# A two-layer graph network: the constant of the cross-graph blocks moved into the small-part buffer, and one exponential turned by TensorE in place of a second one

## The chip, the cores and the metric

One NeuronCore of one Trainium2 chip runs the kernel. The metric is the device time in microseconds (us) of one execution. PE is TensorE, which multiplies matrices and writes PSUM; DVE is VectorE; ACT is ScalarE; POOL is GpSimd; SP is the engine whose queue issues the transfers. They run side by side and wait for each other by semaphores.

## The reference, cut to what matters

128 graphs of 64 nodes with 384 features pass through two graph networks, each followed by a residual and a layer norm. The change is in the second network alone, which has two layers:

```python
u = jnp.einsum('bid,bjd->bij', h, h) / temper
a = jax.nn.softmax(u, axis=-1)
delta = a * adjacency_matrix
attn = delta / (jnp.sum(delta, axis=-1, keepdims=True) + 1e-10)
hl = h @ wl.T + b_l
hs = h @ ws.T + b_s
hr = h @ wr.T + b_r
ctx = einsum('bij,bjd->bid', attn * upper, hl) + diag_a[..., None] * hs + einsum('bij,bjd->bid', attn * lower, hr)
o = (ctx - mean) / jnp.sqrt(var + LN_EPS) * g + beta      # then relu
```

The scores u are symmetric: u[i,j] is u[j,i].

## The kernel before, in words

Two graphs share a tile of 128 rows, four tiles make a group, and the 16 groups go through the second network in pairs: 8 passes of a loop, each with four blocks k = 0 to 3, which are (layer 0, group 0), (layer 0, group 1), (layer 1, group 0), (layer 1, group 1). There are 32 blocks. A tile's 128x128 scores hold the two graphs' own 64x64 blocks on the diagonal and two cross-graph blocks, which must count as nothing in the softmax.

Each number is split in a high part and a small remainder, both of type fp32r, and a product is taken as three matmuls. Every engine runs a list of instructions written out by hand, and each works one block ahead on the scores. In block k, in order:

- PE (`body` of the tensor block): `project` tile 0 UPPER (9 matmuls, L988), then `shift` (L979), then the other projections; ahead of the last two of them `head` transposes the next block's input (L943; for layer 0 also the adjacency, L934); then `score_parts` for the next block (L955, L959), `combine` of tile 0 (L1000), `scores` for the next block (L967, L970), and `combine` of tiles 1 to 3.
- DVE: `add_bias` takes every projection out of its PSUM bank (L1271), with `finish` of the block before (L1323, in layer 1 also L1331) among them, `mask_exp` (L1280), `split_t` (L1242, L1244), the norm statistics of a finished group (L1344 to L1350, blocks 0 and 1 only), `maxima` (L1252 to L1259) for the next block, and `statistics` (L1296 to L1312).
- ACT: high parts (`split_r` L1072, `split_t` L1043, `split_p` L1078), the copy of the small score part (`copy_hlo` L1049), the row sums (L1058) and the exponentials (L1066).
- POOL: the remainders (`split_r` L1147, `split_p` L1160), the diagonal (L1156), square roots and the masks of a new group (L1139).

The PE's projections, combinations and transposes share six PSUM banks (`core_bank`), and a bank comes free when DVE has read it. So PE can be at most six results ahead of DVE. The scores have two banks of their own (`core_u`); in each, two tiles of 128 high columns and 128 small-part columns.

Before the change the scores get to two sets of exponentials in this way. `score_parts` begins each `core_u` bank with a matmul of the identity with a 512-column constant `cross` (-2^100 in the cross-graph blocks). ACT copies the small part to HLO, and `scores` adds it and its transpose. DVE takes the row maxima (MX), negates them (NM), scales them (NT), and multiplies the identity by them (SH, four instructions). ACT makes exp(u - row maximum) with row sums Z into E. Then PE adds, by ones x SH, the negated maximum of each column to the scores, and ACT overwrites E with the exponential of that: the transpose of what it had. DVE and POOL multiply that by the masks.

SP loads a group's x when DVE's `finish` has used the old one (`x_free`).

Of the kernel before, what the change touches and what calls it, by code (L numbers as in the profile page):

```python
# [94 lines left out]
class Core:  # L95
# [3 lines left out]
    def __init__(self, nc, ctx, next_weights):  # L99
# [13 lines left out]
        self.ubank = [ctx.enter_context(nc.psum_tensor(f"core_u{i}", [P, 512], F32)) for i in range(PAIR)]  # L113
# [684 lines left out]
def network1(nc, core, x, adj, b_upper, b_self, b_lower, ln_w, ln_b, out):  # L798
# [28 lines left out]
    with ctx:  # L827
        def sb(name, shape, dt=F32):
            return ctx.enter_context(nc.sbuf_tensor("n1_" + name, shape, dt))

        def sem(name):
            return ctx.enter_context(nc.semaphore("n1_" + name))

        ident, W, X, O, A, bank, ubank = core.ident, core.W, core.X, core.O, core.A, core.bank, core.ubank
        identr, ones = sb("identr", [P, P], F32R), sb("ones", [P, P], F32R)
        cross = sb("cross", [P, BT, 2, P], F32R)
# [28 lines left out]
        ht_hi, u_parts, hlo_done, u_full, u_shifted, z_done = (  # L865
            sem(n) for n in ("ht_hi", "u_parts", "hlo_done", "u_full", "u_shifted", "z_done"))
        shift_ready, e_done, em_done, es_done, dg_done, p_hi, p_lo = (
            sem(n) for n in ("shift_ready", "e_done", "em_done", "es_done", "dg_done", "p_hi", "p_lo"))
# [3 lines left out]
        mx_done, nm_done, bias_ready, den_done = (sem(n) for n in ("mx_done", "nm_done", "bias_ready", "den_done"))  # L872
# [560 lines left out]
```

## Time and profile before

| | us |
|---|---|
| median of three runs | 1926.35 (1924.48 to 1928.04) |
| span of the profiled execution, first to last instruction | 1920.0 |
| what lies around the span, median less span | 6.35 |
| second network, from PE's first work in it to the end | 935.24 to 1920.0 |
| PE busy | 1788.2 (93%) |
| DVE busy | 1500.3 (78%) |
| POOL busy | 800.2 (42%) |
| ACT busy | 659.2 (34%) |

The profiled execution's own device time isn't reported beside its span; the median less the span stands in for what lies around it. A row of the profile names the engine, the line of the code, the tiles written and read, and a count; in brackets is how long the engine sat idle before it, and who released it.

### The profile page before, as it was taken

The page shows a single profiled execution, that of the slowest core. Times are in us where ns is not written, and L with a number is a line of the kernel's source. Part 1 is how long each engine was busy: PE and PEld are TensorE (multiplying, and loading weights), DVE is VectorE, ACT ScalarE, POOL GpSimd, SP SyncE. Part 2 cuts the span into 40 slices and gives each one's busy share as a digit, 9 for nine tenths or more (in the row PEclk, how much of TensorE's full clock was granted, in tenths as well). Part 3 has the DMA queues.
Part 4 walks back from the last instruction along what each step waited for, and adds up shares of the span by engine and source line. Part 5 has one row for each costly group of instructions (what it writes and reads, how often), then busy time and mean ns, then how long its engine had stood idle before and what let it go on. Part 6 is the DMA issues. An engine that isn't in the chain of part 4 may idle for free.

```text
span 1920.0 us, 32356 instructions
## 1 busy us (share of the span) xinstructions
PE 1788.2 (93%) x10312; PEld 1677.2 (87%) x10312; DVE 1500.3 (78%) x3468; ACT 659.2 (34%) x1470; POOL 800.2 (42%) x867
## 2 busy tenths in 40 slices
PE   7999999999999999999699998998989989899994
PEld 6989889898998988898699898998989989899994
DVE  4676766767576676767689989898899988999987
ACT  4233333333333333333433333333323333243332
POOL 2234423433433333443245444554444545455553
PEclk9999999999999999999899999999999999999997
DMA  5010010101101010111300101001010010110100
GB/s 189 1 53 19 17 55 0 53 19 38 34 17 55 0 53 19 36 34 33 108 1 17 55 0 53 19 17 55 0 41 31 17 54 2 36 36 17 53 1 33
DMA packets 58405, 65.76 MB, mean 34 GB/s; under 512 B 18880, under 2 KB 58304, under 8 KB 58304
## 3 DMA queue, kind: packets, MB, share of 16 engines
q1 hardware_dynamic: 58304, 64.76, 10.9%
q14 instruction: 80, 0.66, 0.1%
q8 instruction: 21, 0.34, 0.1%
HBM read 39.58 MB, written 25.17 MB: 34 GB/s over the span
## 4 chain that ended last, share of the span: by engine, by line
PE 24%; DVE 17%; issue 8%; POOL 1%; DVEq 1%; ACT 1%; POOLq 0%; ACTq 0%
PE core_bank L988 15%; PE core_bank L1000 3%; DVE core_o L1312 3%; DVE core_o L1323 2%; DVE core_o L1297 2%; PE core_bank L943 2%; DVE n_st L1301 2%; PE core_u L959 2%; DVE n_hb L1271 2%; DVE n_hs L1271 1%; DVE n_em L1280 1%; DVE n_sh L1259 1%; DVE n_st L1344 1%; PE core_u L955 1%; DVE n_mx L1252 1%
## 5 line engine op out<-in xcount | busy, mean ns | idle before, releaser
L988 PE MATMUL core_bank<-core_w,n_ht 128*128 128x384 f32 x3456 | 637.5, 340 | 53.3 <-DVE n_hs L1271 43.8
L988 PEld LDWEIGHTS core_bank<-core_w,n_ht 128*128 128x128 f32 x3456 | 605.9, 191 | 64.6 <-DVE n_hs L1271 51.1
L306 PE MATMUL core_bank<-n_ht,core_w 128*128 128x512 f32 x1728 | 402.7, 390 | 0.7 <-DVE n_ht L639 0.7
L306 PEld LDWEIGHTS core_bank<-n_ht,core_w 128*128 128x128 f32 x1728 | 323.1, 188 | 66.3 <-DVE n_ht L639 1.1
L1147 POOL TENSOR_TENSOR n_hl<-n_hb,n_hl 128x384 fp32r<-128x384 f32 x256 | 264.8, 1055 | 178.4 <-ACT n_hl L1072 176.2
L1072 ACT ACTIVATE n_hl<-n_hb 128x384 fp32r<-128x384 f32 x256 | 127.3, 523 | 387.8 <-DVE n_hb L1271 387.8
L646 DVE TENSOR_TENSOR n_n<-core_bank,n_n 128x512 fp32r<-128x512 f32 x192 | 128.1, 688 | 148.9 <-ACT n_n L412 131.3
L529 POOL TENSOR_TENSOR n_hl<-n_hb,n_hl 128x384 fp32r<-128x384 f32 x128 | 120.5, 941 | 245.2 <-ACT n_hl L428 217.0
L327 PE MATMUL core_bank<-core_w,n_ht 128*128 128x384 f32 x1152 | 217.3, 337 | 0.0
L412 ACT ACTIVATE n_n<-core_bank 128x512 fp32r<-128x512 f32 x192 | 112.9, 595 | 260.2 <-PE core_bank L306 260.2
L327 PEld LDWEIGHTS core_bank<-core_w,n_ht 128*128 128x128 f32 x1152 | 199.4, 188 | 2.5
L319 PE MATMUL core_u<-n_n,n_ht 128*128 128x256 f32 x1152 | 154.7, 296 | 15.8 <-DVE n_n L646 15.8
L319 PEld LDWEIGHTS core_u<-n_n,n_ht 128*128 128x128 f32 x1152 | 148.2, 202 | 23.8 <-issue 22.9
L1271 DVE TENSOR_TENSOR n_hb<-core_bank,n_bias 128x384 f32<-128x384 f32 x256 | 132.5, 545 | 24.8 <-PE core_bank L988 12.7
L1000 PE MATMUL core_bank<-n_hl,n_p 128*128 128x386 f32 x768 | 146.8, 340 | 0.0
L428 ACT ACTIVATE n_hl<-n_hb 128x384 fp32r<-128x384 f32 x128 | 67.4, 526 | 216.8 <-DVE n_hb L663 216.8
L1165 POOL TENSOR_TENSOR n_fc<-n_vv,n_mhalf 128x4 f32<-128x4 f32 x32 | 42.0, 1313 | 225.6 <-DVE n_vv L1310 225.6
L1000 PEld LDWEIGHTS core_bank<-n_hl,n_p 128*128 128x128 f32 x768 | 131.9, 189 | 0.0
L533 POOL TENSOR_TENSOR n_sd<-n_mv,n_half 128x4 f32<-128x4 f32 x32 | 32.5, 1014 | 230.7 <-DVE n_mv L679 230.7
L663 DVE TENSOR_TENSOR n_hb<-core_bank,n_bias 128x384 f32<-128x384 f32 x128 | 71.0, 555 | 65.6 <-PE core_bank L327 65.5
L1323 DVE SCALAR_TENSOR_TENSOR core_o<-core_o,n_fc,n_beta 128x384 f32<-128x384 f32 x128 | 113.4, 944 | 0.0
L1312 DVE SCALAR_TENSOR_TENSOR core_o<-core_o,n_mv,n_gain 128x384 f32<-128x384 f32 x128 | 102.5, 863 | 0.0
(134 smaller groups left out, 2442.5 us busy)
## 6 DMA issues: line engine op xcount, KB each, us to landing
core_x<-in_x SPq DMA_DIRECT2D x16, 768.0 KB, 4.5
x<-core_o SPq DMA_DIRECT2D x16, 768.0 KB, 3.8
core_x<-x SPq DMA_DIRECT2D x16, 768.0 KB, 4.5
out<-core_o SPq DMA_DIRECT2D x16, 768.0 KB, 3.8
core_a<-in_adj SPq DMA_DIRECT2D x64, 64.0 KB, 3.5
n_raw<-in_L_gnn_W_lin SPq DMA_DIRECT2D x2, 576.0 KB, 7.5
n_raw<-in_L_gnn_Wl SPq DMA_DIRECT2D x2, 576.0 KB, 10.1
n_raw<-in_L_gnn_Wr SPq DMA_DIRECT2D x2, 576.0 KB, 6.9
```

Source lines behind the costliest of these rows:

```text
L306: last = pe.matmul(ps[:, :], lhsT=W[l][side][a][:, k, c * P:(c + 1) * P], rhs=HT[g][b][:, k, :], start=(k == 0 and j == 0), stop=(k == KC ...
L319: last = pe.matmul(ubank[k][:, t * 2 * P:(t + 1) * 2 * P], lhsT=HT[g][a][:, c, cols], rhs=N[b][:, c, :, cols], start=(c == 0 and j == 0), ...
L327: last = pe.matmul(ps[:, 0:D], lhsT=HT[g][a][:, c, t * P:(t + 1) * P], rhs=W[l][2][b][:, c, :], start=(c == 0 and j == 0), stop=(c == KC - ...
L529: pool.tensor_tensor(HL[1][:, t, 0:D], HB[:, t % SLOTS, :], as_f32(HL[0][:, t, 0:D]), ALU.subtract).then_inc(hl_lo, 1)
L646: dve.tensor_tensor(N[1][:, i % KC, i // KC, :], ps[:, :], as_f32(N[0][:, i % KC, i // KC, :]), ALU.subtract).then_inc(drained, 1)
L988: last = pe.matmul(ps[:, 0:D], lhsT=HT[g][:, a, c, t * P:(t + 1) * P], rhs=W[l][m][b][:, c, :], start=(c == 0 and j == 0), stop=(c == KC - ...
L1000: last = pe.matmul(ps[:, 0:HLW], lhsT=PR[a][:, side, t, :], rhs=HL[b][:, side, t, :], start=(side == UPPER and j == 0), stop=(side == LOWE ...
L1072: act.activation(HL[0][:, m, t, 0:D], HB[:, (2 * t + m) % SLOTS, :], ACT.Copy).then_inc(hl_hi, 1)
L1147: pool.tensor_tensor(HL[1][:, m, t, 0:D], HB[:, (2 * t + m) % SLOTS, :], as_f32(HL[0][:, m, t, 0:D]), ALU.subtract).then_inc(hl_lo, 1)
L1271: dve.tensor_tensor(dst, ps[:, 0:D], bias[:, l, m], ALU.add).then_inc(drained, 1)
L1312: ins = dve.scalar_tensor_tensor(O[g][:, t, :], O[g][:, t, :], MV[:, t, 0:1], gain[:, l, :], ALU.subtract, ALU.mult)
L1323: ins = dve.scalar_tensor_tensor(O[g][:, t, :], O[g][:, t, :], FC[:, t:t + 1], beta[:, l, :], ALU.mult, ALU.add)
```

## The change

`cross`, its two matmuls per block, `ones`, NM, SH and the matmuls of `shift` go. The constant now lies in the two cross-graph blocks of HLO, written once at the start; `copy_hlo` writes only the two diagonal blocks, as two instructions on 64 partitions each; `scores`, which adds HLO and its transpose as before, brings the constant in with them. DVE takes all four maxima in one instruction and scales them at once. ACT makes one set of exponentials, with row sums. PE's `turn` transposes them into the high columns of `core_u`, at the place of `shift`, and `mask_exp` reads them there. POOL's `diagonal` waits for the exponentials themselves.

```diff
-                    for b in range(GT // BT):
-                        if c == 0:
-                            pe.matmul(ubank[b][:, :], lhsT=identr[:, :], rhs=cross[:, :, :, :].rearrange("p t s i -> p (t s i)"),
-                                      start=True, stop=True)
-                        for t in range(b * BT, (b + 1) * BT):
-                            cols = slice(t * P, (t + 1) * P)
-                            last = pe.matmul(ubank[b][:, t % BT * 2 * P:(t % BT + 1) * 2 * P], lhsT=HT[g][:, 0, c, cols],
-                                             rhs=HT[g][:, :, c, cols], start=False, stop=(c == KC - 1), skip_group_check=True)
+                    for t in range(GT):
+                        cols = slice(t * P, (t + 1) * P)
+                        last = pe.matmul(both[:, t], lhsT=HT[g][:, 0, c, cols], rhs=HT[g][:, :, c, cols],
+                                         start=(c == 0 and t % BT == 0), stop=(c == KC - 1), skip_group_check=True)
...
-            def shift(it, l, g):
-                n = it * INST + (l * PAIR + g)
-                pe.wait_ge(shift_ready, n + 1)
-                pe.wait_ge(z_done, n + 1)
-                for b in range(GT // BT):
-                    last = pe.matmul(score(b), lhsT=ones[:, :], rhs=SH[:, b * BT:(b + 1) * BT, :],
-                                     start=False, stop=True, skip_group_check=True)
-                last.then_inc(u_shifted, 1)
+            def turn(it, l, g):
+
+                pe.wait_ge(z_done, it * INST + (l * PAIR + g + 1))
+                for t in range(GT):
+                    last = pe.transpose(high[:, t], E[:, t, :], ident[:, :])
+                last.then_inc(et_full, 1)
...
-                for b in range(GT // BT):
-                    ins = act.activation(HLO[:, b * BT:(b + 1) * BT, :], score(b, 1), ACT.Copy)
+                for q in range(2):
+                    own = slice(q * NODES, (q + 1) * NODES)
+                    ins = act.activation(HLO[own, :, own], low[own, :, own], ACT.Copy)
...
-            def exps(it, l, g):
-                n = it * INST + (l * PAIR + g)
-                act.wait_ge(u_shifted, n + 1)
-                for b in range(GT // BT):
-                    ins = act.activation(E[:, b * BT:(b + 1) * BT, :], score(b), ACT.Exp, scale=TEMPER)
-                ins.then_inc(e_done, 1)
...
-                for b in range(GT // BT):
-                    ins = dve.tensor_reduce(MX[:, b * BT:(b + 1) * BT], score(b), AX.X, ALU.max)
-                ins.then_inc(mx_done, 1)
+                dve.tensor_reduce(MX[:, :], high, AX.X, ALU.max).then_inc(mx_done, 1)
                 dve.wait_ge(mx_done, n + 1)
-                dve.tensor_scalar(NM[:, :], MX[:, :], -1.0, None, ALU.mult).then_inc(nm_done, 1)
-                dve.wait_ge(nm_done, n + 1)
-                dve.tensor_scalar(NT[:, :], as_f32(NM[:, :]), TEMPER, None, ALU.mult).then_inc(bias_ready, 1)
-                for t in range(GT):
-                    ins = dve.tensor_scalar(SH[:, t, :], ident[:, :], as_f32(NM[:, t:t + 1]), None, ALU.mult)
-                ins.then_inc(shift_ready, 1)
+                dve.tensor_scalar(NT[:, :], MX[:, :], -TEMPER, None, ALU.mult).then_inc(bias_ready, 1)
...
                 dve.wait_ge(p_lo, n + 1)
-                dve.wait_ge(e_done, n + 1)
+                dve.wait_ge(et_full, n + 1)
                 for side in (UPPER, LOWER):
-                    ins = dve.tensor_tensor(EM[:, side], E[:, :, :], AM[g][:, side], ALU.mult)
+                    ins = dve.tensor_tensor(EM[:, side], high, AM[g][:, side], ALU.mult)
                 ins.then_inc(em_done, 1)
```

On PE, from the last projections of a block to the second projection of the next one, the program before has (`n_cross` is the constant, `n_ht` the split input, `n_hlo` the small part, `n_sh` SH):

```order
L988 MATMUL core_bank<-core_w,n_ht 128x384 x9
L952 REGISTER_ALU
L955 MATMUL core_u<-n_cross,n_identr 128x512
L959 MATMUL core_u<-n_ht 128x256 x2
L955 MATMUL core_u<-n_cross,n_identr 128x512
L959 MATMUL core_u<-n_ht 128x256 x2
...
L988 MATMUL core_bank<-core_w,n_ht 128x384 x9
L979 MATMUL core_u<-n_sh,n_ones 128x2x128 x2
```

and the changed one, at the same place (`n_e` is E):

```order
L981 MATMUL core_bank<-core_w,n_ht 128x384 x9
L950 REGISTER_ALU
L953 MATMUL core_u<-n_ht 128x256 x4
...
L981 MATMUL core_bank<-core_w,n_ht 128x384 x9
L973 MATMUL core_u<-core_ident,n_e 128x128 x4
```

The two matmuls of 512 columns are gone, and behind the first nine projection matmuls four transposes stand where two matmuls of 256 columns stood. Nothing else of PE's order moves.

On DVE, between the last projection taken out of its bank and the statistics, the program before has

```order
L1252 TENSOR_REDUCE n_mx<-core_u 128x2 x2
L1255 TENSOR_SCALAR n_nm<-n_mx 128x4
L1257 TENSOR_SCALAR n_nt<-n_nm 128x4
L1259 TENSOR_SCALAR n_sh<-core_ident,n_nm 128x128 x4
```

and, where the changed program takes the maxima and where it masks,

```order
L1233 TENSOR_REDUCE n_mx<-core_u 128x4
L1235 TENSOR_SCALAR n_nt<-n_mx 128x4
...
L1246 TENSOR_TENSOR n_hs<-core_bank,n_bias 128x384
L1255 TENSOR_TENSOR n_em<-core_u,n_am 128x512 x2
L1246 TENSOR_TENSOR n_hb<-core_bank,n_bias 128x384 x2
```

Eight instructions became two, and the two of the masking read `core_u` instead of `n_e`; their place between the projections is the old one.

## Rows read from the trace of the kernel before

**Rows 1.** The page, part 1: busy time of PE and its weight loads.
```profile
PE 1788.2 (93%) x10312; PEld 1677.2 (87%) x10312; DVE 1500.3 (78%) x3468; ACT 659.2 (34%) x1470; POOL 800.2 (42%) x867
```

**Rows 2.** Timeline of PE, one steady pass: start, length, instruction [idle before <-releaser].
```profile
1213.54 0.39 PE L979 MATMUL core_u<-n_sh,n_ones 128*128 128x256 f32 x2
...
1225.84 3.42 PE L988 MATMUL core_bank<-core_w,n_ht 128*128 128x384 f32 x18 [0.98 <-DVE n_hs L1271]
...
1269.80 0.39 PE L979 MATMUL core_u<-n_sh,n_ones 128*128 128x256 f32 x2
...
1282.65 3.39 PE L988 MATMUL core_bank<-core_w,n_ht 128*128 128x384 f32 x18 [1.53 <-DVE n_hs L1271]
...
1286.74 1.52 PE L943 MATMUL core_bank<-core_ident,core_x 128*128 128x128 f32 x12 [0.27 <-DMA core_x<-x]
...
1299.58 0.39 PE L979 MATMUL core_u<-n_sh,n_ones 128*128 128x256 f32 x2
...
1309.36 1.86 PE L988 MATMUL core_bank<-core_w,n_ht 128*128 128x384 f32 x9 [1.58 <-DVE n_hb L1271]
...
1316.76 4.74 PE L988 MATMUL core_bank<-core_w,n_ht 128*128 128x384 f32 x18 [3.36 <-DVE n_hs L1271]
...
1334.56 0.39 PE L979 MATMUL core_u<-n_sh,n_ones 128*128 128x256 f32 x2
```

**Rows 3.** Timeline of PE, first blocks of the network, and the last L979.
```profile
946.48 0.47 PE L979 MATMUL core_u<-n_sh,n_ones 128*128 128x256 f32 x2 [1.38 <-ACT n_e L1058]
...
961.30 1.47 PE L943 MATMUL core_bank<-core_ident,core_x 128*128 128x128 f32 x12
...
965.74 0.39 PE L955 MATMUL core_u<-n_cross,n_identr 128*128 128x512 f32 x1
965.97 0.40 PE L959 MATMUL core_u<-n_ht 128*128 128x256 f32 x2
...
974.08 0.39 PE L979 MATMUL core_u<-n_sh,n_ones 128*128 128x256 f32 x2
...
1872.10 0.39 PE L979 MATMUL core_u<-n_sh,n_ones 128*128 128x256 f32 x2
```

**Rows 4.** Timeline of DVE, from maxima to statistics, at three of four blocks.
```profile
1208.97 0.76 DVE L1252 TENSOR_REDUCE n_mx<-core_u 128x2 f32<-128x256 f32 x2 [0.49 <-PE core_u L970]
...
1212.15 0.20 DVE L1296 TENSOR_SCALAR n_ss<-core_bank,n_dg 128x1 f32<-128x1 f32 x1
...
1265.23 0.76 DVE L1252 TENSOR_REDUCE n_mx<-core_u 128x2 f32<-128x256 f32 x2 [1.83 <-PE core_u L970]
...
1267.09 0.21 DVE L1296 TENSOR_SCALAR n_ss<-core_bank,n_dg 128x1 f32<-128x1 f32 x1
...
1295.19 0.76 DVE L1252 TENSOR_REDUCE n_mx<-core_u 128x2 f32<-128x256 f32 x2
...
1298.34 0.21 DVE L1296 TENSOR_SCALAR n_ss<-core_bank,n_dg 128x1 f32<-128x1 f32 x1
```

**Rows 5.** POOL's masks at the first of those places, from its timeline.
```profile
1209.68 1.81 POOL L1139 TENSOR_SCALAR_AFFINE_SELECT n_am<-n_at 128x512 f32<-128x512 f32 x3
```

**Rows 6.** One line each: DVE's masking in either network; duration ns min/median/max.
```profile
L656 DVE TENSOR_TENSOR n_um<-core_u,n_sm x62: 679/691/695, 36.7 to 876.5; 128x512 f32<-128x512 f32 x62
L1280 DVE TENSOR_TENSOR n_em<-n_e,n_am x64: 682/1206/1357, 955.3 to 1887.3; 128x512 f32<-128x512 f32 x64
```

**Rows 7.** Timelines of DVE and POOL around one masking.
```profile
1227.10 2.48 DVE L1280 TENSOR_TENSOR n_em<-n_e,n_am 128x512 f32<-128x512 f32 x2
...
1226.89 2.14 POOL L1147 TENSOR_TENSOR n_hl<-n_hb,n_hl 128x384 fp32r<-128x384 f32 x2 [2.52 <-ACT n_hl L1072]
```

**Rows 8.** Timelines of DVE and ACT, block 3 of the same pass.
```profile
1289.92 1.89 DVE L1242 TENSOR_TENSOR n_ht<-core_bank,n_ht 128x512 fp32r<-128x512 f32 x3 [0.48 <-ACT n_ht L1043]
...
1289.31 1.56 ACT L1043 ACTIVATE n_ht<-core_bank 128x512 fp32r<-128x512 f32 x3
```

**Rows 9.** Timeline of DVE where the next pass begins.
```profile
1308.75 0.56 DVE L1271 TENSOR_TENSOR n_hb<-core_bank,n_bias 128x384 f32<-128x384 f32 x1 [1.80 <-PE core_bank L988]
1310.93 0.56 DVE L1271 TENSOR_TENSOR n_hb<-core_bank,n_bias 128x384 f32<-128x384 f32 x1 [1.62 <-issue]
```

**Rows 10.** PE in the last block of all, from its timeline.
```profile
1890.14 3.41 PE L988 MATMUL core_bank<-core_w,n_ht 128*128 128x384 f32 x18 [1.80 <-DVE n_hs L1271]
```

**Rows 11.** Table by stage: us, busy of PE, PEld, DVE, ACT, POOL, PE clock, DMA.
```profile
1317.00:1321.00 4.00, 4.00 (x17) 4.00 (x18) 4.00 (x7) 1.38 (x3) 2.14 (x2) 0.67 0.65 197
```

More of the change, by code:

```diff
@@ L112, in __init__ @@
         self.bank = [ctx.enter_context(nc.psum_tensor(f"core_bank{i}", [P, 512], F32)) for i in range(RING)]
-        self.ubank = [ctx.enter_context(nc.psum_tensor(f"core_u{i}", [P, 512], F32)) for i in range(PAIR)]
+        self.upair = ctx.enter_context(nc.psum_tensor("core_u", [P, PAIR, 512], F32))
+        self.ubank = [self.upair[:, i] for i in range(PAIR)]
         self.next_mats = [(next_weights[m][l], l, m) for l in range(LAYERS) for m in range(3)]
@@ L832, in sem @@
             return ctx.enter_context(nc.semaphore("n1_" + name))
-        ident, W, X, O, A, bank, ubank = core.ident, core.W, core.X, core.O, core.A, core.bank, core.ubank
-        identr, ones = sb("identr", [P, P], F32R), sb("ones", [P, P], F32R)
-        cross = sb("cross", [P, BT, 2, P], F32R)
+        ident, W, X, O, A, bank = core.ident, core.W, core.X, core.O, core.A, core.bank
+        identr = sb("identr", [P, P], F32R)
         bias = sb("bias", [P, LAYERS, 3, D])
@@ L864, in network1 @@
         x_free, a_free, stored = ([sem(f"{n}{g}") for g in range(PAIR)] for n in ("x_free", "a_free", "stored"))
[L865 to L868, printed above, removed]
+        ht_hi, u_parts, hlo_done, u_full, z_done, et_full = (
+            sem(n) for n in ("ht_hi", "u_parts", "hlo_done", "u_full", "z_done", "et_full"))
+        em_done, es_done, dg_done, p_hi, p_lo = (
+            sem(n) for n in ("em_done", "es_done", "dg_done", "p_hi", "p_lo"))
         hl_hi, hl_lo = sem("hl_hi"), sem("hl_lo")
@@ L871, in network1 @@
             sem(n) for n in ("var_ready", "sd_ready", "o_ready", "var2_ready", "rs_ready", "nb_ready", "o_out"))
-        mx_done, nm_done, bias_ready, den_done = (sem(n) for n in ("mx_done", "nm_done", "bias_ready", "den_done"))
+        mx_done, bias_ready, den_done = (sem(n) for n in ("mx_done", "bias_ready", "den_done"))
         v_done = sem("v_done")
@@ L875, in network1 @@
         identr_made, cross_made = sem("identr_made"), sem("cross_made")
-        def score(b, part=0):
-            return ubank[b][:, :].rearrange("p (t s i) -> p s t i", t=BT, s=2)[:, part]
+        both = core.upair[:, :, :].rearrange("p b (t s) -> p (b t) s", t=BT)
+        high, low = both[:, :, 0:P], both[:, :, P:2 * P]
         xg = x.rearrange("(g t p) d -> g p t d", p=P, t=GT)
@@ L1009, in body @@
                     project(it, l, g, 0, (UPPER,))
-                    shift(it, l, g)
+                    turn(it, l, g)
                     project(it, l, g, 0, (LOWER, SELF))
@@ L1057, in row_sums @@
                 for t in range(GT):
[L1058 removed]
+                    ins = act.activation(E[:, t, :], high[:, t], ACT.Exp, scale=TEMPER, bias=NT[:, t:t + 1],
                                          accum_out=Z[g][:, t:t + 1])
                 ins.then_inc(z_done, 1)
[L1062 to L1067 removed]
             def split_r(it, l, g, t, which=(UPPER, LOWER)):
@@ L1101, in body @@
                         copy_hlo(*ahead)
-                        row_sums(*ahead)
                         exps(*ahead)
@@ L1110, in _ @@
             copy_hlo(0, 0, 0)
-            row_sums(0, 0, 0)
             exps(0, 0, 0)
@@ L1120, in _ @@
         def _(pool):
-            pool.memset(as_f32(ones[:, :]), 1.0)
             pool.memset(scratch2[:, 0, :], 0.0).then_inc(p_lo, 1)
@@ L1154, in diagonal @@
                 pool.wait_ge(dg_done, n + 1)
-                pool.wait_ge(e_done, n + 1)
+                pool.wait_ge(z_done, n + 1)
                 pool.tensor_tensor(ES[:, :, :], E[:, :, :], AM[g][:, 2], ALU.mult).then_inc(es_done, 1)
@@ L1388, in _ @@
             split_t(0, 0, 0)
-            dve.wait_ge(made, 1)
             maxima(0, 0, 0)
```

19 lines of the change are left out of this document (8 added, 11 removed).

## The prediction

> **What bounds the kernel now.** I read the page first. PE is busy 1788.2 us of 1920.0 [rows 1], so 132 us at most are idle in all, and I asked where in the second network these lie. Next came PE's timeline, with `shift` (L979) as the mark, since it stands once in each block. One steady pass runs from 1213.54 to 1334.56, 121.02 us [rows 2]: blocks 1 and 2 together 56.26, block 3 29.78, block 0 of the next pass 34.98 (each counted from its L979 to the next block's). Between 946.48, the first, and 974.08, the second, no wait for DVE lies on PE, and the block takes 27.60 [rows 3]. That is PE's own work, an adjacency transpose included. So a steady pass of four such blocks would be at most 110.4, and 10.6 us of it are PE waiting, or running at the lower clock.
>
> The reader is to see in [rows 2] who ends those waits: always DVE, with `n_hs` or `n_hb` read out of a bank, but for 0.27 on a load of x. PE is six banks ahead of DVE and runs out of them. DVE itself is in one long row from the maxima through `statistics`, `finish` and the first projections. What starts this row is PE's `scores` (DVE sat idle 0.49 and 1.83 before the maxima in [rows 4]). So the loop is: scores on PE, maxima to `n_hs` on DVE, projections and `score_parts` on PE, scores again. Only in block 2 is PE the bound by itself. The edge of the loop adds a part that the change doesn't touch: DVE's first two `n_hb` of a pass stand behind gaps of 1.80 and 1.62 [rows 9]. The first gap is put down to PE, which had stopped for want of banks by then, so I take both as DVE's own restart.
>
> **The change, PE.** A cross matmul holds the queue 965.97 - 965.74 = 0.23 [rows 3]; two go, -0.46 a block. `shift` is two matmuls of half as many columns, which I take at half of that each, -0.23. The four transposes cost as those of `head`: 1.47 for 12 [rows 3], 0.12 each, so +0.49. Net -0.20 a block. Their cost has no direct row; from below it is 0.23 for all four (as the matmuls they replace), from above four times the 0.39 in which a lone L979 pair ends [rows 2], 1.56. The head's transposes are of the same size and type with the same identity, so I take 0.49.
>
> **DVE, maxima.** From the first maximum to the first `n_ss` it takes 1267.09 - 1265.23 = 1.86 in block 2's row, but 3.18 and 3.15 in the rows at 1208.97 and 1295.19 [rows 4]. POOL's three mask instructions lie beside the former from 1209.68 to 1211.49 [rows 5]. After the change one reduction over 512 stands there; it can't be far under the 0.76 of the two, I take 0.68. Behind it comes one small scaling, about 0.15 with its wait. So 1.86 becomes 0.83, -1.0. With the masks beside it, the scaling and the small `n_nb` may each still wait for one mask instruction (1.81 / 3 = 0.60): 3.15 becomes about 1.5, -1.65; from below -1.0, as in the undisturbed block, and from above -2.3 if neither waits.
>
> **DVE, masking.** Two inputs in SBUF: 1206 ns at the median, but 682 at the least. The first network has the same product, of 512 elements, with one input in `core_u`: 679 to 695 [rows 6]. What lies beside the slow ones is POOL's L1147, 1226.89 to 1229.03 against 1227.10 to 1229.58 [rows 7]. After the change the product has the first network's form, 0.69 each: 2.48 becomes about 1.30, -1.2 a block. From below nothing is won, if POOL slows this form too; L656 speaks against that. The Trainium skill, SBUF — State Buffer, section "Who interferes with whom", says that a DVE instruction with at most one SBUF input outside the two-port modes doesn't contend with GpSimd, while one with two does, by an exclusive lock; by that rule the -1.2 holds, and by its opposite the masking would win nothing. The trace agrees as far as [rows 6] go.
>
> **Where this lands.** The -1.2 is not on the path by itself, since it stands behind the `n_hs` that releases PE. It counts in block 3: masking sets when `n_hb` of tile 3 is there, that lets ACT go on to the high parts at 1289.31, and these hold DVE's `n_ht` by 0.48 [rows 8]. After it come the final statistics and the maxima at 1295.19, which did not wait for PE [rows 4]. So these maxima come earlier by the masking, until PE's scores hold them: those ended just ahead of 1295.19 and come 0.46 earlier, so I take 0.65 in all.
>
> ACT loses two exponentials, and its copies keep their number and 256 elements each. It isn't on the path: PE reaches `turn` nine projections and three combinations behind the scores. POOL's diagonal waits for an earlier event and stands behind its square root anyway. `turn` waits only for what `shift` already waited for (z_done), which now comes about 0.8 earlier. Queued behind it are projections with all banks at stake, so a late one would hurt at once.
>
> By blocks of a steady pass:
> - Block 0 (34.98): maxima 0.65 earlier, then 1.65 less to `n_ss`; the rest, restart gaps, `finish` and the lower clock, stays: -2.3.
> - Blocks 1 and 2 (56.26): 2 x -0.20, and the wait of 0.98, 1.15 by PE's pace (2.76 us earlier at DVE through cross, maxima and masking cover it): -1.6.
> - Block 3 (29.78): cross 0.46 and maxima 1.0 come off both the `n_hs` chain (wait 1.53) and the load of x behind `finish` (wait 0.27): -1.5.
>
> Together -5.4. From 946.48 to 1872.10 [rows 3] there are 31 blocks: a first pass whose blocks 0 to 2 sit at PE's floor (-0.6 - 1.5 = -2.1), six steady passes (-32.4), and blocks 0 to 2 of the last (-3.9). Ahead of 946.48 cross and maxima stand in the open, about -1.2. In the last block the waits of 1.53 in [rows 2]'s manner and 1.80 [rows 10] shrink by maxima and masking, -2.7. Sum -42.3: the span goes from 1920.0 to 1877.7. The median before lies 6.35 over the span, so I forecast 1884.
>
> **The rivals.**
> - *The clock stays up.* Each pass PE waits 3.36 and then runs 18 matmuls in 4.74 instead of 3.39 [rows 2], with a granted clock of 0.67 of full in that stretch, so partly at 1.2 GHz and partly at 2.4 [rows 11]. If the shorter waits spare it that, a further 1.4 to 2.6 in some seven passes, -10 to -18: 1866 to 1874. Against it: the wait of 3.36 lies between the second `n_hb` and `n_hs` of one `finish`, which the change leaves as long.
> - *DVE gains less.* POOL still holds up the masking, or the blocks with masks win only 1.0: block 0 -1.4, others a bit less, some -4 a pass, 1893 to 1901.
> - *Transposes are dear.* At 1.56 for the four, +1.1 a block against my sum, which falls on PE wherever it is the bound: +25 to +35, 1909 to 1919. The Trainium skill, TensorE: Matmul & The Clock Gate, "Part 4: PE-mode transpose", has about 390 ns for a lone one and about 275 ns inside a kernel; four at 390 give 1.56, four at 275 give 1.10. The 0.12 of the head's in a row is against it, though that row writes one bank and `turn` writes two.
> - *Slower: `turn` waits.* PE is in order, and behind `turn` stands everything. If the exponentials came so late that each block waited, the price is that wait times 32; it decides from 42 / 32 = 1.3 us a block up; at 2 us the time is 1884 + 64 = 1948. PE never waited at L979 in the steady pass [rows 2], where the same event came later, and only the first block shows 1.38 there [rows 3]. That makes this nearly excluded.
> - *No change*: only if DVE's own queue restarts swallow what it gains in each block; the gaps in [rows 9] come once a pass.
>
> **How the numbers follow.** Forecast (1874 to 1893): 0.62. Clock up: 0.15. DVE gains less: 0.13. Dear transposes: 0.06. Turn waits or other loss: 0.02, no change 0.02. The range 1866 to 1901 takes in the first three. A difference of 0.2% (4 us) is about what a measurement can tell. Faster gets 0.96, same 0.02, slower 0.02.
>
> **What would show it.** In the profile after: masking at some 690 ns, flat; the first maximum to the first `n_ss` 0.8 to 0.9 in blocks 2 and 3, and about 1.5 where masks are made; blocks 1 and 2 at 27.2 to 27.4 with no wait of PE; block 3 near 28.3; block 0 near 32.7 with the 3.4 wait and the dip of the clock still there; four transposes in about 0.5. Wrong would be a wait of PE at `turn`, a masking still over 1 us, or a block 2 longer than before.

## The result, and the profile after

The changed kernel takes 1864.14 us (median of 4 runs, 1862.63 to 1864.98) against 1925.41 (1923.12 to 1928.04) beside it: ratio 0.9682, 95% interval 0.9668 to 0.9695. The span went from 1920.0 to 1861.9, -58.1 where the forecast had -42.3. It is faster, as forecast, but the span fell by 15.8 more than that, and the time lies just under the whole range of 1866 to 1901.

Part 1 of the page of the changed kernel, as [rows 1]:

```profile
PE 1764.2 (95%) x10312; PEld 1662.8 (89%) x10312; DVE 1425.2 (77%) x3275; ACT 640.9 (34%) x1406; POOL 785.8 (42%) x866
```

PE's timeline of the changed kernel over one steady pass, as [rows 2]; `turn` is L973 and the projections are L981:

```profile
1182.21 3.40 PE L981 MATMUL core_bank<-core_w,n_ht 128*128 128x384 f32 x18 [1.63 <-DVE n_hs L1246]
...
1186.55 1.52 PE L941 MATMUL core_bank<-core_ident,core_x 128*128 128x128 f32 x12 [0.50 <-DMA core_x<-x]
...
1199.02 0.60 PE L973 MATMUL core_u<-core_ident,n_e 128*128 128x128 f32 x4
...
1225.94 0.60 PE L973 MATMUL core_u<-core_ident,n_e 128*128 128x128 f32 x4
...
1252.88 0.60 PE L973 MATMUL core_u<-core_ident,n_e 128*128 128x128 f32 x4
1253.23 11.18 PE L981 MATMUL core_bank<-core_w,n_ht 128*128 128x384 f32 x63
1265.13 3.40 PE L981 MATMUL core_bank<-core_w,n_ht 128*128 128x384 f32 x18 [0.72 <-DVE n_hs L1246]
...
1269.31 1.52 PE L941 MATMUL core_bank<-core_ident,core_x 128*128 128x128 f32 x12 [0.34 <-DMA core_x<-x]
...
1281.78 0.60 PE L973 MATMUL core_u<-core_ident,n_e 128*128 128x128 f32 x4
```

Blocks 1 and 2 take 26.92 and 26.94, without a wait, and block 3 takes 28.90. The waits of 1.58, 0.32 and 3.36 in block 0 have become one of 1.63 for DVE, and one of 0.50 for x is new there. The 18 matmuls behind the 1.63 take 3.40, not 4.74. In the kernel before they took 5.98 just ahead of the pass of [rows 2]:

```profile
1194.50 5.98 PE L988 MATMUL core_bank<-core_w,n_ht 128*128 128x384 f32 x18 [3.38 <-DVE n_hs L1271]
```

The four transposes hold PE 1253.23 - 1252.88 = 0.35.

DVE's timeline of the changed kernel, as [rows 4] and [rows 9]: the loop entrance of one pass, then maxima and first `n_ss` in blocks 0 and 2, and what DVE meets behind them.

```profile
1175.15 1.02 DVE L1246 TENSOR_TENSOR n_hb<-core_bank,n_bias 128x384 f32<-128x384 f32 x2 [0.81 <-PE core_bank L981]
...
1194.41 0.69 DVE L1233 TENSOR_REDUCE n_mx<-core_u 128x4 f32<-128x512 f32 x1
...
1195.72 0.22 DVE L1271 TENSOR_SCALAR n_ss<-core_bank,n_dg 128x1 f32<-128x1 f32 x1
...
1248.28 0.69 DVE L1233 TENSOR_REDUCE n_mx<-core_u 128x4 f32<-128x512 f32 x1 [2.62 <-PE core_u L965]
...
1249.20 0.22 DVE L1271 TENSOR_SCALAR n_ss<-core_bank,n_dg 128x1 f32<-128x1 f32 x1
...
1251.51 0.22 DVE L1271 TENSOR_SCALAR n_ss<-core_bank,n_dg 128x1 f32<-128x1 f32 x1 [0.27 <-PE core_bank L993]
```

The two maxima-to-`n_ss` stretches are 1.31 and 0.92; that of block 3, where masks are made too, is 1.21 (3.15 before). At the loop entrance the gap of 1.62 between the two `n_hb` is gone, and the first is 0.81, not 1.80. New is a wait of 0.27 for PE's last combination.

The masking by itself, one line for all passes, as [rows 6]:

```profile
L1255 DVE TENSOR_TENSOR n_em<-core_u,n_am x64: 671/675/681, 955.8 to 1829.9; 128x512 f32<-128x512 f32 x64
```

The next table holds, for every kernel of this study, the mean length of the blocks over passes 3 to 7, read from the starts of L979 or its successor in each trace, and the ratio of its time to the kernel before.

| kernel | block 0 | 1 | 2 | 3 | pass | ratio [interval] |
|---|---|---|---|---|---|---|
| before | 35.31 | 28.78 | 27.47 | 29.83 | 121.4 | 1 |
| after | 29.99 | 26.93 | 26.93 | 28.92 | 112.8 | 0.9682 [0.9668, 0.9695] |
| e1, before, code moved | 34.65 | 28.79 | 27.44 | 29.81 | 120.7 | 0.9981 [0.9970, 0.9993] |
| e2, after, code moved | 31.28 | 26.93 | 26.93 | 28.88 | 114.0 | 0.9721 [0.9704, 0.9739] |
| e3, after, stores late | 29.72 | 26.93 | 26.93 | 29.30 | 112.9 | 0.9701 [0.9684, 0.9718] |
| e4, before, masking alone | 34.75 | 28.33 | 27.07 | 29.81 | 120.0 | 0.9939 [0.9919, 0.9958] |
| e5, after, masking undone | 30.89 | 27.20 | 26.96 | 28.85 | 113.9 | 0.9738 [0.9722, 0.9754] |
| e6, before, constant alone | 35.32 | 28.69 | 27.37 | 29.45 | 120.8 | 0.9961 [0.9946, 0.9975] |
| e7, after, SH put back | 31.61 | 27.66 | 26.93 | 29.16 | 115.4 | 0.9787 [0.9771, 0.9804] |
| e8, after, turned three times | 30.15 | 27.81 | 27.81 | 28.91 | 114.7 | 0.9762 [0.9745, 0.9778] |
| e9, after, DVE +0.5 | 30.57 | 26.95 | 26.96 | 28.85 | 113.3 | 0.9694 [0.9677, 0.9712] |
| e10, after, DVE +2.1 | 33.15 | 26.95 | 26.96 | 28.87 | 115.9 | 0.9794 [0.9777, 0.9812] |
| e11, after, SELF ahead | 31.03 | 26.95 | 26.95 | 29.20 | 114.1 | 0.9737 [0.9718, 0.9757] |

A steady pass won 8.6 us where 5.4 were forecast: block 0 -5.3 for -2.3, blocks 1 and 2 -2.4 for -1.6, block 3 -0.9 for -1.5. So three terms of the sum were off, one of them the other way.

The mean of block 0 mixes passes that differ. Behind a long wait of PE the granted clock falls to half in some passes, that is to 1.2 GHz, and the 18 matmuls behind that wait then take 4.7 to 5.0 us, or 5.7 to 6.1, where they take 3.4 at the full clock. Sorted by these matmuls, the same five passes have a block 0 of (number of passes in brackets):

| kernel | 3.4 | 4.7 to 5.0 | 5.7 to 6.1 |
|---|---|---|---|
| before | none | 34.98 to 35.29 (4) | 36.17 (1) |
| e1 | none | 34.14 to 34.25 (3) | 35.30 to 35.42 (2) |
| e4 | none | 34.47 to 34.59 (4) | 35.69 (1) |
| e6 | none | 34.65 to 34.77 (3) | 36.16 to 36.30 (2) |
| after | 29.91 to 30.13 (5) | none | none |
| e2 | 30.90 to 31.03 (3) | 31.67 to 31.87 (2) | none |
| e5 | 30.47 to 30.56 (3) | 31.43 to 31.49 (2) | none |
| e7 | 30.87 (1) | 31.63 to 31.89 (4) | none |

A comparison within a column is nearly free of the clock. Where a mean and a column differ below, the column counts.

### The profile page after: what moved, and what is told of

It reads as the page before. It is cut to its first block and busy times, and to the rows that moved or that the text cites. A ratio compares the mean times of both kernels' runs of the same rounds, so it can differ in the third digit from the quotient of the medians.

```text
span 1861.9 us, 32065 instructions
## 1 busy us (share of the span) xinstructions
PE 1764.2 (95%) x10312; PEld 1662.8 (89%) x10312; DVE 1425.2 (77%) x3275; ACT 640.9 (34%) x1406; POOL 785.8 (42%) x866
## 5 line engine op out<-in xcount | busy, mean ns | idle before, releaser
L981 PE MATMUL core_bank<-core_w,n_ht 128*128 128x384 f32 x3456 | 625.6, 337 | 16.1 <-DVE n_hs L1246 16.1
L981 PEld LDWEIGHTS core_bank<-core_w,n_ht 128*128 128x128 f32 x3456 | 597.2, 188 | 21.2 <-DVE n_hs L1246 21.2
L1131 POOL TENSOR_TENSOR n_hl<-n_hb,n_hl 128x384 fp32r<-128x384 f32 x256 | 251.9, 1005 | 168.6 <-ACT n_hl L1059 166.1
L530 POOL TENSOR_TENSOR n_hl<-n_hb,n_hl 128x384 fp32r<-128x384 f32 x128 | 120.4, 941 | 246.7 <-ACT n_hl L429 218.5
L328 PE MATMUL core_bank<-core_w,n_ht 128*128 128x384 f32 x1152 | 217.3, 337 | 0.0
L413 ACT ACTIVATE n_n<-core_bank 128x512 fp32r<-128x512 f32 x192 | 112.9, 595 | 262.3 <-PE core_bank L307 262.3
L328 PEld LDWEIGHTS core_bank<-core_w,n_ht 128*128 128x128 f32 x1152 | 199.4, 188 | 2.5
L1298 DVE SCALAR_TENSOR_TENSOR core_o<-core_o,n_fc,n_beta 128x384 f32<-128x384 f32 x128 | 117.3, 974 | 0.0
```

The costliest lines, as they stand in the source:

```text
L328: last = pe.matmul(ps[:, 0:D], lhsT=HT[g][a][:, c, t * P:(t + 1) * P], rhs=W[l][2][b][:, c, :], start=(c == 0 and j == 0), stop=(c == KC - ...
L530: pool.tensor_tensor(HL[1][:, t, 0:D], HB[:, t % SLOTS, :], as_f32(HL[0][:, t, 0:D]), ALU.subtract).then_inc(hl_lo, 1)
L981: last = pe.matmul(ps[:, 0:D], lhsT=HT[g][:, a, c, t * P:(t + 1) * P], rhs=W[l][m][b][:, c, :], start=(c == 0 and j == 0), stop=(c == KC - ...
L1131: pool.tensor_tensor(HL[1][:, m, t, 0:D], HB[:, (2 * t + m) % SLOTS, :], as_f32(HL[0][:, m, t, 0:D]), ALU.subtract).then_inc(hl_lo, 1)
L1298: ins = dve.scalar_tensor_tensor(O[g][:, t, :], O[g][:, t, :], FC[:, t:t + 1], beta[:, l, :], ALU.mult, ALU.add)
```

## The experiments

### Code moved (e1, e2)

I had noticed that DVE's program in the changed kernel is shorter ahead of the loop, so its entrance lies at another place in memory. Counted in the program's listing it is 1016 instructions before and 984 after. The trace shows fetches of 8192 bytes of code. I guessed that the kernel before enters its loop 8 instructions ahead of the edge of such a piece, and the changed one 40; no trace shows where the edges lie. Tiny memsets, 24 in e1 and 32 in e2, move the entrance.

```diff
             split_t(0, 0, 0)
...
+            for n in range(24):            # e1; 32 in e2
+                dve.memset(padding[:, n:n + 1], 0.0)
             maxima(0, 0, 0)
```

> The kernel before, with 24 tiny DVE memsets put in where DVE idles 3 us ahead of its first maxima, so that all later DVE code lies 24 instructions further on. Theory (placement): the second gap of 1.62 us at DVE's loop entrance comes from code that is fetched in pieces, whose edge lies a few instructions behind the entrance; moved by 24, the edge is ahead of it. The second gap goes, PE's wait at n_hs gets shorter, perhaps with the drop of the clock: -1.6 to -3.5 us in each of six passes, 1904 to 1916 us. Rival (the gap belongs to what the change takes away): nothing moves, 1925 +-2 us, the gap of 1.6 stays.

> The changed kernel with 32 such memsets, which put its DVE loop entrance as near to the end of a code piece as the kernel before had it. Theory (placement): a second gap of 1.6 to 2.1 us comes back at the loop entrance, block 0 gets 1.6 to 3.5 us longer in each of six passes, 1874 to 1885 us. Rival: 1864 +-2 us, one gap as before.

Medians 1921.13 (before 1923.51) and 1869.70 us. DVE's timeline at the entrance in e1:

```profile
1308.61 1.02 DVE L1271 TENSOR_TENSOR n_hb<-core_bank,n_bias 128x384 f32<-128x384 f32 x2 [1.80 <-PE core_bank L988]
```

and in e2:

```profile
1290.34 0.56 DVE L1246 TENSOR_TENSOR n_hb<-core_bank,n_bias 128x384 f32<-128x384 f32 x1 [0.70 <-PE core_bank L981]
1292.64 0.56 DVE L1246 TENSOR_TENSOR n_hb<-core_bank,n_bias 128x384 f32<-128x384 f32 x1 [1.75 <-POOL n_hl L1131]
```

The second gap goes from one kernel and comes up in the other, in all five steady passes, and the fetches per pass go with it: 6 before and 5 in e1, 5 after and 6 in e2. That the gap hangs on where the code lies and on nothing that the change computes is shown; where the pieces begin and end isn't. The price was under my expectation: a pass gets 0.7 shorter in e1 and 1.2 longer in e2, not 1.6 or more, and both times (1921 and 1870) lie between my two ranges. In e1 DVE is 1.7 us earlier behind the entrance, but `finish` (L1323), which took 2.96 in the gap's shadow in the same pass before, has its first three of four instructions take 3.18: POOL now works beside it. And PE still waits 3.01 at `n_hs`. Of the smaller price, part is the clock: e1 has two passes with the dearer drop where the kernel before has one. Within the columns of the second table the gap is worth some 0.9 in e1 and 1.0 in e2. So placement is 0.2% (e1) to 0.4% (e2, by the ratios) of the 3.2%.

### The store and the fetch (e3)

```diff
                 for g in range(PAIR):
                     load(it + 1, g)
+                for g in range(PAIR):
                     store(it, g)
```

> The changed kernel, where SP issues both loads of a pass ahead of both stores, so that the store of group 0 no longer runs when DVE goes back to its loop entrance. Theory: the 8 KB of code that DVE waits for queue behind the 768 KB of the store (fetched 1.9 us after the branch); without the store they come at once, the first gap of 0.8 shrinks to nothing, block 0 is 0.5 to 1.0 shorter: 1857 to 1861 us. Rival: the fetch has its own fixed time, 1864 +-2 us. If the later store makes DVE wait for its O tile, the time rises, and the wait is seen at the statistics of block 0.

1865.64 us, not faster than the changed kernel. The gap went, as expected, but the gain went elsewhere. Means over five steady passes, in us from DVE's branch at the loop end, from the packets and instructions in the traces:

```
kernel                    first packet    fetch of    first    second n_hb
                          of store        code        n_hb     behind it
before                     +0.41          2.96        4.99     2.18
e1, before, code moved     +0.40          2.95        4.97     0.47
e4, before, masking        +0.52          2.46        4.48     2.15
e6, before, constant       +0.03          2.68        4.71     2.22
after                      -0.76          1.96        4.00     0.47
e2, after, code moved      -0.75          1.87        3.90     2.24
e5, after, masking undone  -0.86          1.89        3.93     0.47
e7, after, SH put back     -1.72          1.33        3.35     0.47
e3, after, stores late     none near      1.02        3.11     0.47
```

With no store beside it the code is fetched 1.0 us after the branch, and by and large the later the store begins, the later the fetch, up to 3.0. e4 breaks this order: its store begins last, and its fetch comes at 2.46. The first `n_hb` follows the fetch by 2.0 to 2.1 in every row. The last pass is a control that each trace holds: there DVE doesn't jump back, no fetch starts in the 2.9 us behind the branch, and the first `n_hb` starts at 3.1 in each kernel, with the store beside it or without. So the restart waits for a fetch that only the jump brings. At 3.1 the instruction before `n_hb` is done, so e3 has nothing left to gain there. That the fetch is held up by the transfers of SP's queue is shown by e3; that it is the store alone isn't, because e3's edit also takes the adjacency loads of 64 KB (L891) away from the branch. DVE's first gap in e3 is gone (the `n_hb` at 1289.08 follow L1288 without one), PE's wait at `n_hs` is 0.72, and then the next thing is late: x. Block 0 gets 0.3 shorter, and block 3, where the wait for x goes from 0.34 to 0.77, 0.4 longer.

```profile
1296.11 3.42 PE L982 MATMUL core_bank<-core_w,n_ht 128*128 128x384 f32 x18 [0.72 <-DVE n_hs L1247]
...
1301.04 1.52 PE L942 MATMUL core_bank<-core_ident,core_x 128*128 128x128 f32 x12 [1.06 <-DMA core_x<-x]
```

Why is the store 1.2 us earlier against the branch after the change? ACT's timeline before the change and after it:

```profile
1300.01 0.66 ACT L1066 ACTIVATE n_e<-core_u 128x256 f32<-128x256 f32 x2 [2.04 <-PE core_u L979]
1300.56 2.50 ACT L1084 ACTIVATE core_o<-core_o,n_nb,n_rs 128x384 f32<-128x384 f32 x4
```

```profile
1166.74 0.22 ACT L1052 ACTIVATION_READ_ACCUMULATOR n_e<-core_u,n_nt 128x1 f32 x1
1166.83 2.50 ACT L1071 ACTIVATE core_o<-core_o,n_nb,n_rs 128x384 f32<-128x384 f32 x4
```

Before, the normalisation that releases the store stood behind the second exponentials, which waited 2.04 for PE's `shift`. That set is gone, so ACT goes on at once. This is read from the two timelines; no run moves the store by it alone.

### Masking alone, and undone (e4, e5)

```diff
 # e4, in the kernel before (high is the view of both score banks):
-                    ins = dve.tensor_tensor(EM[:, side], E[:, :, :], AM[g][:, side], ALU.mult)
+                    ins = dve.tensor_tensor(EM[:, side], high, AM[g][:, side], ALU.mult)
 # e5, in the changed kernel: the same line the other way
```

> The kernel before, with the masking alone changed: it reads the score bank and not the exponentials in E, so that its results are masked scores and not masked exponentials (the output is another), and nothing is transposed. One padding memset keeps the code where it was. Theory: masking falls from 1.2 to 0.68 us each, and only block 3's maxima profit, 0.65 a pass: 1918 to 1922 us. Rival (masking counts in more blocks, through the high parts that ACT makes behind it): -1.2 in two or three blocks, 1895 to 1910 us.

> The changed kernel with the masking alone put back on E in SBUF; PE still transposes the exponentials and DVE still waits for it, but the attention isn't turned (the output is another). Theory (masking holds banks and high parts in every block, as blocks 1 and 2 of the run with the masking moved alone showed, 27.06 for 27.53 where PE is the bound): masking goes back to 1.2 us each, blocks 1 and 2 rise by 0.3 to 0.5, block 3 and 0 by 0.5 to 1.2: 1874 to 1886 us. Rival, as in the forecast (only 0.65 a pass): 1868 to 1870 us.

e4 takes 1910.49 us, -13.0 against the 1923.51 beside it, well past the theory's 1918 and half a us short of the rival's range. Its line, and that of e5:

```profile
L1283 DVE TENSOR_TENSOR n_em<-core_u,n_am x64: 671/673/681, 954.9 to 1875.3; 128x512 f32<-128x512 f32 x64
```

```profile
L1255 DVE TENSOR_TENSOR n_em<-n_e,n_am x64: 681/1209/1351, 956.1 to 1838.4; 128x512 f32<-128x512 f32 x64
```

Where E lies decides it. POOL is what E meets there: of the 64 in the kernel before, the two that hardly any POOL instruction overlaps (25 ns and none) take 682 and 684, and all others 1194 and more. In the changed kernel 62 of the 64 lie beside POOL too, and none takes over 681. The gain isn't where I had put it. Block 3 of e4 is unchanged (29.81), blocks 1 and 2 lose 0.4 each, and block 0 0.5 to 0.6. PE's timeline in block 1, before the change and in e4:

```profile
1229.10 1.66 PE L943 MATMUL core_bank<-core_ident,core_o 128*128 128x128 f32 x12
1230.57 3.42 PE L988 MATMUL core_bank<-core_w,n_ht 128*128 128x384 f32 x18
...
1233.87 0.50 PE L955 MATMUL core_u<-n_cross,n_identr 128*128 128x512 f32 x1
...
1235.87 1.22 PE L1000 MATMUL core_bank<-n_hl,n_p 128*128 128x386 f32 x6
```

```profile
1225.30 1.47 PE L946 MATMUL core_bank<-core_ident,core_o 128*128 128x128 f32 x12
1226.53 3.39 PE L991 MATMUL core_bank<-core_w,n_ht 128*128 128x384 f32 x18
1229.76 0.39 PE L958 MATMUL core_u<-n_cross,n_identr 128*128 128x512 f32 x1
...
1231.64 1.22 PE L1003 MATMUL core_bank<-n_hl,n_p 128*128 128x386 f32 x6
```

The 12 transposes hold PE 1.47 before and 1.23 in e4, the 18 projections 3.30 and 3.23, the score parts 2.00 and 1.88: 0.43 in all, in waits too short to be listed with a releaser. One of them can be laid beside DVE's row behind the masking of 2.48 [rows 7]:

```profile
1229.51 1.01 DVE L1271 TENSOR_TENSOR n_hb<-core_bank,n_bias 128x384 f32<-128x384 f32 x2
```

The first of these two is done at 1230.07, and the ninth transpose starts at 1230.11, 0.24 behind the eighth, where the others stand 0.11 apart. In e4 all stand 0.11 apart. I had taken those stretches as PE's own work. In the changed kernel, where PE is the bound in these blocks anyway, undoing the masking costs nothing in block 2 and 0.3 in block 1; its +8.7 us lie mostly in block 0 (+0.9, and +0.5 without the two of the five passes that show the lower clock again), the rest in block 1 and in the last pass. 1872.82 us lies between the theory's 1874 and the rival's 1870: the theory had each of blocks 1 and 2 rise by 0.3 to 0.5, and block 3 by 0.5 or more, which didn't rise at all.

### The constant alone (e6)

```diff
-                        if c == 0:
-                            pe.matmul(ubank[b][:, :], lhsT=identr[:, :], rhs=cross..., start=True, stop=True)
-                                             rhs=HT[g][:, :, c, cols], start=False, stop=(c == KC - 1), ...)
+                                             rhs=HT[g][:, :, c, cols], start=(c == 0 and t % BT == 0), stop=(c == KC - 1), ...)
...
-                for b in range(GT // BT):
-                    ins = act.activation(HLO[:, b * BT:(b + 1) * BT, :], score(b, 1), ACT.Copy)
+                for q in range(2):
+                    own = slice(q * NODES, (q + 1) * NODES)
+                    ins = act.activation(HLO[own, :, own], low[own, :, own], ACT.Copy)
```

> The kernel before with the constant in HLO alone: no cross matmuls, ACT copies the two diagonal blocks; two padding memsets keep the code where it was. Theory (sum of the forecast): 0.46 off the way from head to scores in the blocks where maxima wait for PE, less where DVE's split of the input holds score_parts: 0.25 to 0.46 a block, 1911 to 1917 us. Rival (nothing, since DVE's split comes last everywhere): 1922 to 1926 us.

1916.69 us against 1924.26, -7.6, in the expected range. It is 0.4 in block 3 and 0.1 in blocks 1 and 2. The mean of block 0 stands still, but only because two passes have the dearer drop of the clock, not one; with the usual drop it is 0.3 to 0.5 shorter, with the dearer one no shorter. So the 0.46 of the two matmuls on PE is won in one or two blocks of four as long as DVE is slow.

### The maxima (e7)

```diff
                 dve.tensor_scalar(NT[:, :], MX[:, :], -TEMPER, None, ALU.mult).then_inc(bias_ready, 1)
+                for t in range(GT):
+                    dve.tensor_scalar(SH[:, t, :], ident[:, :], MX[:, t:t + 1], None, ALU.mult)
```

> The changed kernel with the four identity-times-maximum instructions of DVE put back behind the scaling (read by nobody); the loop entrance then has 20 instructions to the edge of its code piece, not 40. Theory (maxima are on the path of blocks 0 and 3; in 1 and 2 DVE waits 2.6 us for PE's scores and would hide them): 0.8 in block 3 and 0.8 to 1.5 in block 0, +13 to +20: 1877 to 1884 us. Rival (on the path of all blocks): +25 to +35 us.

1882.94 us, +18.8 against 1864.14, in the theory's range, though partly by other ways: block 0 +1.6, block 1 +0.7 (PE waits 0.44 there again), block 3 +0.2. With these four instructions PE's long wait is back, and the lower clock behind it in four of the five passes:

```profile
1187.91 4.98 PE L982 MATMUL core_bank<-core_w,n_ht 128*128 128x384 f32 x18 [2.43 <-DVE n_hs L1249]
...
1217.55 3.42 PE L982 MATMUL core_bank<-core_w,n_ht 128*128 128x384 f32 x18 [0.44 <-DVE n_hs L1249]
```

At the full clock block 0 is 30.87, so 0.9 is the instructions' own. Beside POOL's masks:

```profile
1201.78 1.64 DVE L1238 TENSOR_SCALAR n_sh<-core_ident,n_mx 128x128 fp32r<-128x128 f32 x4
...
1203.86 0.20 DVE L1274 TENSOR_SCALAR n_ss<-core_bank,n_dg 128x1 f32<-128x1 f32 x1
```

The maxima begin at 1200.98, so the stretch to `n_ss` is 2.88, 1.57 longer than in the changed kernel. Of that 0.65 comes back at the loop entrance, where the first `n_hb` is 3.35 behind the branch and not 4.00.

### The price of a transposition (e8)

```diff
-                for t in range(GT):
-                    last = pe.transpose(high[:, t], E[:, t, :], ident[:, :])
+                for _ in range(3):
+                    for t in range(GT):
+                        last = pe.transpose(high[:, t], E[:, t, :], ident[:, :])
```

> The changed kernel that transposes its exponentials three times over into the same place: eight more transposes a block. Theory: 0.36 us for four, so +0.72 a block where PE is the bound (1 and 2), less in 0 and 3, where PE waits later anyway: +12 to +20, 1876 to 1884 us. Rival (a transposition is dear, 1.1 to 1.56 for four): +2 to +3 a block, over 1910 us.

1878.21 us. Blocks 1 and 2 rise from 26.93 to 27.81, 0.88 for eight, 0.11 each; blocks 0 and 3 hide all but 0.2. So the rival of dear transposes is out: four cost 0.35 to 0.44.

### The wait and the clock (e9, e10)

```diff
                         ended = finish(it, before, *divmod((k - 1) % INST, PAIR))
+                    if ended and k == 0:
+                        for n in range(4):             # 1 in e9
+                            dve.memset(idle[:, n, :], 0.0)
                     add_bias(it, l, g, 0, (SELF,))
```

> The changed kernel with one memset of 512 columns (about 0.45 us) on DVE behind finish of a final layer in block 0, that is between the load's release and the n_hs that PE waits for. PE's wait there goes from 1.65 to about 2.1. Theory (only a wait of 2.2 to 2.6 or more is followed by a lower clock): no drop, or a rare one, +0.45 in each of seven passes: 1866 to 1869 us. Rival (the clock drops by something else): same time, so nothing told by this one alone.

> The same with four memsets, about 1.8 us, so that PE waits about 3.4 as in the kernel before. Theory: the clock drops behind that wait in each pass as before, 18 matmuls take 4.7 to 6.0 us and not 3.4, block 0 is 1.8 + 1.3 to 2.6 longer: +22 to +31, 1886 to 1895 us. Rival (the lower clock has nothing to do with the wait): +1.8 a pass alone, 1876 to 1879 us.

1866.09 and 1883.63 us. e10's timeline of PE and the table by stage behind the wait, then that table for the changed kernel:

```profile
1301.38 4.96 PE L981 MATMUL core_bank<-core_w,n_ht 128*128 128x384 f32 x18 [3.74 <-DVE n_hs L1246]
...
1302.00:1306.00 4.00, 4.00 (x15) 4.00 (x15) 3.90 (x8) 2.70 (x5) 2.52 (x3) 0.57 0.24 88
```

```profile
1295.00:1299.00 4.00, 3.86 (x22) 3.59 (x22) 4.00 (x9) 2.34 (x4) 1.89 (x3) 1.00 0.66 197
```

The memsets take 2.11. Block 0 grows by 3.16, although the wait for x (0.46) went under it. The rest is the 18 matmuls at 4.96 and not 3.40, with a granted clock of 0.57 over 4 us, a part at 1.2 GHz. The wait is 3.7 to 3.8 in the five steady passes, and all five show the drop, where the changed kernel shows none. So the wait sets off the drop, and the drop costs some 1.6 us of these matmuls. The total, +19.5, is between my two ranges: I had 1.3 to 2.6 for the drop and had forgotten that x is hidden. In e9, in its expected range, the waits were 2.1 to 2.2. Two of five passes show the drop, which is the whole of its mean +0.6 in block 0; the other three are as long as in the changed kernel.

### One bank earlier (e11)

```diff
-                    add_bias(it, l, g, 0, (UPPER, LOWER))
+                    add_bias(it, l, g, 0)
...
                         ended = finish(it, before, *divmod((k - 1) % INST, PAIR))
-                    add_bias(it, l, g, 0, (SELF,))
```

> The changed kernel with the SELF result of tile 0 taken out of its bank ahead of finish, so that PE gets a bank 5 us earlier. Theory (in blocks 0 and 3 the load of x behind finish is the next thing that PE waits for): the wait of 1.65 at n_hs goes, the wait for x grows by as much and by 0.47, as finish ends later: 1864 to 1868 us. Rival (DVE's banks are the only bound of blocks 0 and 3): -1 to -2 a pass, 1849 to 1857 us.

1873.27 us, slower than either had it. PE's timeline:

```profile
1183.86 1.84 PE L981 MATMUL core_bank<-core_w,n_ht 128*128 128x384 f32 x9 [0.38 <-DVE n_hb L1246]
1185.54 0.60 PE L932 MATMUL core_bank<-core_ident,core_a 128*128 128x128 f32 x4
1188.48 1.52 PE L941 MATMUL core_bank<-core_ident,core_x 128*128 128x128 f32 x12 [2.34 <-DVE n_hb L1246]
```

PE gets its bank and then stands 2.34 ahead of the transposes of x. The row names DVE, but these matmuls read what the load brings, and DVE had been done; with `finish` 0.47 later, x is too. Two passes have the lower clock behind that wait. So x is the next bound of blocks 0 and 3, by 0.3 to 0.5, and the rival is out.

## Why the prediction was right and wrong

**What bounds the kernel: right.** The loop of scores, maxima, `n_hs` and banks is what the change shortened, and blocks 1 and 2 are now PE alone.

**PE's own work: undersized gain.** "That is PE's own work" took 27.60 for the floor of a block, and block 2 with it for PE alone. The block of 27.60 is still 27.57 in e4, but the two behind it fall from 27.53 and 27.55 to 27.06 and 27.05, and block 2 of a steady pass from 27.47 to 27.07: these held 0.4 to 0.5 of short waits that the masking caused. The transposes were 0.35 to 0.44, not 0.49.

**Masking: size right, place wrong.** -1.2 was forecast, 2.48 to 1.27 came. "The -1.2 is not on the path by itself" is the step of this term that failed: alone it gives 13 us, where I had 0.65 a pass in one block. It works in blocks 0, 1 and 2, through the banks (the ninth transpose in e4's section) and, as DVE's split waits 1.08 for ACT's high parts in block 1 of either trace, probably through these; in block 3, the one for which I had worked it out, e4 shows nothing. The Trainium skill, SBUF — State Buffer, section "Who interferes with whom", lets a DVE instruction with two SBUF inputs contend with a GpSimd instruction that reads SBUF, and one with at most one not, outside the two-port modes. The traces agree: e4 has 673 ns and e5 1209.

**Maxima: right.** 0.92 and 1.31 for 0.83 and 1.5. In block 3 the -1.5 came to -0.9. PE's wait for `n_hs` went from 1.53 to 0.72 only, and x is still late (0.34). DVE now meets PE's last combination (0.27), which fits a new wait in the place of one removed; no run tests it. That this term fell short while the others came out too small is chance, and kept the total nearer.

**"The rest, restart gaps, `finish` and the lower clock, stays": the step that failed, wrong in each but `finish`.** This is what put the time out of the range. I forecast -2.3 for block 0 and it was -5.3. The runs size the parts: the second gap, 0.9 to 1.0 a pass (e1, e2), is the place of the code; the first `n_hb` came 1.0 sooner behind the branch, with the earlier store (table of e3); and the lower clock, 1.7 a pass on average in the 18 matmuls, went with the long wait (e10). The new wait for x takes 0.5 back. With the forecast's -2.3 these make about -5.4, an estimate, for the -5.3 measured; that they simply add isn't shown. The forecast's rival of the clock was right in that the drop vanished; its argument against, that the 3.36 lies inside one `finish`, overlooked that PE arrives at it later once it no longer waits at the `n_hb` before: 3.36 became 1.63. e1 shows that the gap alone doesn't do it, with 3.01 and the drop in every pass.

**The sum itself: two slips.** Between the two L979 lie 31 blocks, but the terms cover 30: block 3 of the first pass, -1.5 by the forecast's own price, is left out. And the 6.35 that was put around the span is too much: in every timed run of this record that has both numbers, the time lies 1.7 to 3.0 over the span (2.2 between median and span here). So 4.1 of the 19.9 us by which 1884 was missed come from this term and not from the change. In the span the 31 blocks fell by 56.7 for 38.4, and the last by 1.8 for 2.7.

**ACT "isn't on the path": probably wrong.** By the timelines its order matters for when a store starts, and so for a fetch.

**Rivals.** Dear transposes and a wait at `turn` are out (0.11 each in e8; no wait at L973 in a steady pass). The 390 and 275 ns that the forecast took from the Trainium skill, TensorE: Matmul & The Clock Gate, "Part 4: PE-mode transpose", are that page's for bf16, and these transposes are fp32. The traces have 270 to 333 ns for the record of one (e8), 272 at the median, which agrees with the 275, but in a row each holds PE 0.11 us. The first L973 stands at 946.87, where 946.48 was L979: PE entered the network 1.3 us later in that execution, so of the forecast -1.2 at the start some 0.9 came.

## What to carry to other kernels

An operand moved from SBUF to PSUM (e4, 13.0 us) can be worth more than two matmuls a block removed (e6, 7.6), when POOL works beside it: look at the spread of one instruction's duration, the shortest is what it costs alone. Don't take the best block of a trace as an engine's own work before its short stretches have been laid beside each other, matmul for matmul. Before a mean over passes is read, sort the passes by the clock they were granted. And where an engine stands still at a loop entrance, ask what its code fetch queues behind, and how far the entrance is from the next fetch, before calling the gap fixed; each edit of the program moves it.

## What the runs showed of the hardware

- DVE's restart at a backward branch waits for a fetch of 8192 bytes, 1.0 us after the branch with no transfer beside it (e3) and up to 3.0 with a store of 768 KB just begun (before); the first instruction behind it starts 2.0 to 2.1 us after the fetch. Where the branch isn't taken, in the last pass, no fetch precedes it. At one place of the loop entrance a second gap of some 1.7 us follows (before, e2), at another none (e1, after).
- A DVE product of 512 fp32 with both inputs in SBUF takes 1206 ns at the median beside POOL and 682 where POOL hardly overlaps it (before); with one input in PSUM it takes 671 to 681, beside POOL in 62 of 64 (after, e4).
- PE's granted clock was lower behind all 20 waits of 3.3 us and more in the steady passes of four traces (before, e4, e6, e10), behind 17 of the 28 from 2.1 to 3.1 (e1, e2, e5, e7, e9, e11), and behind none of 2.0 and less. Outside these passes one wait of 1.8 was followed by it (last block of e1), and five of 2.8 to 3.0 weren't (before, e4, e6, e10). 18 projection matmuls behind a drop took 1.3 to 1.6 us longer than 3.40 in most passes, and 2.3 to 2.7 in some (5.98, before).
- A transposition of 128x128 fp32 in a row of its kind holds PE 0.11 us (e8: 0.88 for eight).
